# Moving steps of copies, relu, exponential, logarithm and products by one or two states in a selective-scan kernel

**Profiler page.** The page is one execution under the profiler, slowest core; times in us unless marked ns, Lnnn a source line. Parts: engine busy times, 40 slices in busy tenths (PEclk is TensorE's granted clock), DMA queues, the critical chain, the costliest instruction groups (busy, mean ns, idle before and its releaser), DMA issues.

```text
span 3008.7 us, 37589 instructions; the slowest of 8 cores (2985.8 to 3008.7 us)
## 1 busy us (share of the span) xinstructions
PE 2342.6 (78%) x10048; PEld 963.0 (32%) x10048; DVE 2641.0 (88%) x1584; ACT 2064.0 (69%) x2690; POOL 2454.5 (82%) x844
## 2 busy tenths in 40 slices
PE   5976888878776777777868788788768778778789
PEld 3432333333232233222323333333323333333334
DVE  5756999999979999999889999999798998898961
ACT  5756777777767777777667777777666666666641
POOL 5767998898869888888878888888688988888842
PEclk9988999999998888888889999999879999999899
DMA  8885222233233222222132223212252232232234
GB/s 228 220 225 163 65 58 64 70 85 71 57 78 116 71 70 70 64 69 61 60 137 67 70 70 99 70 57 67 84 179 74 92 102 74 91 102 81 77 104 134
DMA packets 158371, 285.55 MB, mean 95 GB/s; under 512 B 76559, under 2 KB 78991, under 8 KB 156824
## 3 DMA queue, kind: packets, MB, share of 16 engines
q1 hardware_dynamic: 154712, 260.08, 27.5%
q0 software_dynamic: 3456, 23.07, 5.2%
HBM read 235.00 MB, written 92.15 MB: 109 GB/s over the span
## 4 chain that ended last, share of the span: by engine, by line
PE 32%; DVE 29%; issue 18%; ACT 13%; POOL 5%; DMA 3%; DVEq 1%; SPq 1%; ACTq 0%; POOLq 0%
DVE hb L855 23%; PE psf L1196 9%; PE psf L1265 7%; ACT psf L1074 6%; PE psf L1310 5%; POOL pbf L1504 4%; PE psf L1251 3%; PE psf L1298 3%; DVE dl L820 2%; PE psf L1215 2%; ACT uc L981 1%; DVE yb L833 1%; ACT L1074 1%; ACT zr L962 1%; DMA lnx<-x_tm 1%
## 5 line engine op out<-in xcount | busy, mean ns | idle before, releaser
L1504 POOL TENSOR_TENSOR pbf<-wu,brep 128x2048 bf16<-128x2048 bf16 x512 | 2076.8, 4065 | 318.1 <-DVE hb L855 298.6
L855 DVE TENSOR_TENSOR_SCAN hb<-psf,hst,pbf 128x1024 bf16<-128x1024 f32 x768 | 1749.9, 2331 | 113.6 <-ACT psf L1074 103.5
L1074 ACT ACTIVATE psf<-dl,aneg 128x1024 f32<-128x1024 f32 x1024 | 1134.4, 1113 | 453.3 <-DVE hb L855 436.7
L1265 PE MATMUL psf<-hb,idb 128*128 128x512 bf16 x2048 | 595.7, 422 | 401.7 <-DVE hb L855 401.0
L855 DVE TENSOR_TENSOR_SCAN hb<-psf,pbf 128x1024 bf16<-128x1024 f32 x256 | 568.6, 2271 | 62.5 <-ACT psf L1074 40.1
L1251 PE MATMUL psf<-uc,wdt 128*128 128x512 bf16 x2032 | 513.1, 416 | 134.3 <-ACT uc L981 128.7
L1265 PEld LDWEIGHTS psf<-hb,idb 128*128 128x128 bf16 x2048 | 188.1, 105 | 765.4 <-issue 657.4
L1196 PE MATMUL psf<-xh,win 128*128 128x512 bf16 x1536 | 392.8, 402 | 11.0 <-ACT uc L981 9.8
L1251 PEld LDWEIGHTS psf<-uc,wdt 128*128 128x128 bf16 x2032 | 211.2, 106 | 431.1 <-issue 240.7
L1215 PE MATMUL psf<-upre,cdg 128*128 128x512 bf16 x1024 | 234.9, 382 | 0.1
L1196 PEld LDWEIGHTS psf<-xh,win 128*128 128x128 bf16 x1536 | 157.4, 103 | 221.5 <-issue 66.9
(11 more groups left out here) (100 smaller groups left out, 1753.2 us busy)
## 6 DMA issues: line engine op xcount, KB each, us to landing
wdt<-wdt_sp SPq DMA_DIRECT2D x64, 512.0 KB, 3.7
win<-win_sp SPq DMA_DIRECT2D x48, 512.0 KB, 3.5
lnx<-x_tm SPq DMA_DIRECT2D x44, 512.0 KB, 4.2
brep<-b_sp SPq DMA_DIRECT2D x32, 512.0 KB, 6.3
out_tm<-lnx SPq DMA_DIRECT2D x32, 512.0 KB, 2.8
yb_sp<-yb SPq DMA_DIRECT2D x63, 256.0 KB, 3.5
cdg<-cd_sp SPq DMA_DIRECT2D x48, 256.0 KB, 3.0
sz_sp<-zr SPq DMA_DIRECT2D x48, 256.0 KB, 2.7
```

The source lines that it names most:

```text
L855: h.tensor_tensor_scan(hb[:, m % 8, :], decays(m), pbf[:, m // 2 % 3, s % 2, :], 0.0 if c == 0 else hst[:, j, s:s + 1], ALU.mult, ALU.add) ...
L1074: h.activation(decays(m), dl[:, q % 2, :], AF.Exp, scale=aneg[:, q % NJ, s:s + 1]).then_inc(a_da, 1)
L1265: x = h.matmul(yps[:, p * HT:(p + 1) * HT], idb[:], hb[:, m % 8, p * HT:(p + 1) * HT], start=(s == 0), stop=False)
L1504: h.tensor_tensor(pbf[:, m // 2 % 3], wu[:, q % 2, None, :].broadcast_to([128, 2, TS]), brep[:, 2 * k:2 * k + 2, :], ALU.mult).then_inc(g_ ...
```

**Starting point.**

| what | value |
|---|---|
| median of 3 runs | 3011.45 us (3010.27 to 3084.87) |
| profiled execution, time | 3010.46 us |
| profiled execution, span of the slowest core | 3008.7 us (cores 2985.8 to 3008.7) |
| granted TensorE clock, mean of a core | 0.907 to 0.911 |
| VectorE busy | 2641.0 us (88%) |
| GpSimd busy | 2454.5 us (82%) |
| TensorE busy | 2342.6 us (78%) |
| ScalarE busy | 2064.0 us (69%) |
| scan L855 after ScalarE's decay L1074, waits of VectorE | 143.7 us in 102 waits |

**Reference program.**

```python
# x: (8, 4096, 1024); D_MODEL 1024, D_INNER 2048, D_STATE 16
xn  = layernorm(x)                                   # also the residual
xz  = (layernorm(xn) * ln_gamma + ln_beta) @ in_proj_w
u, z = split(xz, 2)                                  # 2048 channels each
u   = silu(depthwise_conv(u, conv_w, 4 taps, causal) + conv_b)
Bm  = (u @ x_proj_w)[..., 16:]
delta = softplus(u @ dt_proj_w + dt_proj_b)
A   = -exp(A_log)
# for each time step t: h = h * exp(delta*A) + (u*delta) * Bm ; y_t = h.sum(-1)
y   = (selective_scan(u, delta, A, Bm) + u * D_param) * silu(z)
s   = y @ out_proj_w + xn
g   = silu(tanh(xn @ weight @ aux_weight1 @ aux_weight2 + bias))
return x + s * g
```

**Patch.** The diff changes only the tables: the states at which pieces are issued. In every ordinary slot the second half's logarithm goes from state 9 to 10, the second half of the projection u from 13 to 12, and the first copy of z from 15 to 16. The second chunk has its first softplus step at 7 instead of 8 and its first u product at 10 instead of 11; the last chunk has its first softplus step at 9 instead of 7. In the 15th slots z is issued at 4 in both halves, and the relu goes to 8 and 10 (not in the first chunk). In the 16th slots the copies of u go from the state before the slot to state 0, the first half of the convolution as well in the first two chunks, the logarithm one state earlier, and the copies of the merged weights one state later. Some changed entries are overridden by another table or never used (x and xo of STEP, e and eo of LAST).

```diff
--- before.py
+++ after.py
@@ -26,39 +26,35 @@
 SY = (3, 6)
 LAG, Y0 = 1, 7
 STEP = {
-    "d": (4, 5), "rl": (6, 7), "ex": (7, 8), "ln": (8, 9), "dd": (9, 10),
+    "d": (4, 5), "rl": (6, 7), "ex": (7, 8), "ln": (8, 10), "dd": (9, 10),
     "e": (10, 11), "eo": (11, 12), "m": (10, 11), "mo": (11, 12),
-    "u": (12, 13), "uo": (13, 14), "z": (14, 15), "zo": (15, 16),
-    "v": (16, 17), "vs": (20,), "es": (20,), "zs": (20,),
-    "x": (7,), "xo": (9,), "g": (16,),
-}
+    "u": (12, 12), "uo": (13, 14), "z": (14, 15), "zo": (16, 16),
+    "v": (16, 17), "vs": (20,), "es": (20,), "zs": (20,), "x": (7,),
+    "xo": (8,), "g": (16,)}
 NEXT = {
-    "z": (4, 5), "zo": (5, 6), "e": (5, 6), "eo": (6, 7), "d": (6, 7),
-    "rl": (7, 9), "ex": (8, 10), "ln": (9, 11), "dd": (10, 12),
+    "z": (4, 4), "zo": (5, 6), "e": (5, 6), "eo": (6, 7), "d": (6, 7),
+    "rl": (8, 10), "ex": (8, 10), "ln": (9, 11), "dd": (10, 12),
     "u": (11, 12), "uo": (12, 13), "v": (13, 13), "vo": (14, 14),
-    "vs": (17,), "es": (17,), "zs": (17,),
-}
+    "vs": (17,), "es": (17,), "zs": (17,)}
 LAST = {
-    "u": (-2, -1), "uo": (-1, -1), "v": (-1, 0), "vs": (1,),
-    "x": (3,), "xo": (5,), "d": (6, 7), "rl": (8, 9), "ex": (9, 10),
-    "ln": (10, 11), "dd": (11, 12), "e": (12, 13), "eo": (13, 14),
-    "m": (12, 13), "mo": (13, 14),
-}
+    "u": (-2, -1), "uo": (0, 0), "v": (0, 0), "vs": (1,), "x": (3,),
+    "xo": (5,), "d": (6, 7), "rl": (8, 9), "ex": (9, 10), "ln": (9, 10),
+    "dd": (11, 12), "e": (14, 15), "eo": (13, 14), "m": (12, 13),
+    "mo": (14, 15)}
 MORE = [
     {"vs": (19,), "es": (19,), "zs": (19,), "uo": (13, 15)},
-    {"rl": (6, 8), "dd": (8, 9), "u": (11, 12)},
+    {"rl": (6, 8), "dd": (7, 9), "u": (10, 12)},
     {"vs": (19,), "es": (19,), "zs": (19,)},
-    {"g": (17,), "dd": (7, 10), "d": (4, 4)}]
+    {"g": (17,), "dd": (9, 10), "d": (4, 4)}]
 MNEXT = [
-    {"d": (6, 6), "rl": (7, 8), "ex": (8, 9), "ln": (9, 10),
-     "dd": (10, 11)},
-    {"rl": (6, 9), "g": (17,)},
-    {"dd": (9, 11)}]
+    {"d": (6, 6), "rl": (7, 8), "ex": (8, 9), "ln": (9, 10), "dd": (10, 11)},
+    {"rl": (8, 10), "g": (17,)},
+    {"dd": (9, 10)}]
 MLAST = [
-    {"z": (12, 14), "zo": (13, 15), "d": (5, 6), "eo": (14, 14),
+    {"z": (12, 12), "zo": (14, 16), "d": (5, 6), "eo": (14, 14),
      "rl": (9, 10)},
     {},
-    {"v": (0, 1), "xo": (4,), "ex": (8, 10), "x": (4,), "zs": (21,)}]
+    {"v": (0, 1), "xo": (5,), "ex": (8, 10), "x": (4,), "zs": (20,)}]
 OJ = {1: 2, 2: 2, 3: 1, 4: 2, 5: 1, 6: 2, 7: 2, 8: 1, 9: 2, 10: 1, 11: 2,
       12: 2, 13: 1, 14: 2, 15: 1}
 OF, OS = (9, 13), (11, 18)
```

**Outcome.** The kernel now needs 1.3% less time.

The changed kernel takes 2974.59 us (median of 4 runs; 2973.89 to 3063.99) where the kernel before takes 3012.08 us beside it. The ratio is 0.9871 with a 95% interval of 0.9843 to 0.9899, so it is faster by 37.5 us, 1.3% by the ratio. One execution in each set lies 2 to 3% higher, with the cores of a die at a lower granted clock; the ratio leaves those out.

What follows compares the result with a forecast made beforehand. The prediction took VectorE to bound the kernel wherever the scan runs, so that only its waits could shrink. Its terms, 6 + 7.5 + 6 - 3, about 17 us, took 3011 to 2994 us, with a range of 2972 to 3016 us.

Steps and rivals of the forecast that it cites:

- What bounds the kernel: Wherever the scan runs, VectorE bounds the kernel; no work is added or removed, so only VectorE's waits can shrink.
- The seams: 15th and 16th slots: 6 us from relus, 7.5 us from input copies, other moves within 6 us shared with ordinary slots.
- the relus of the second and third chunks: 15th slots: moving the second relu from state 9 to 10 lets the decay go first; 3 us each, 6 in all.
- the two copies of u: Three seams: copies of the convolution's input follow state 0's decay, so the scan's 2.57 us wait should go; 7.5 us.
- The ordinary slots: Mid-chunk: at most about 5 us per 200 us to win; put at 6 us together with the other seam moves.
- the smaller seam moves: Seams: z matmuls earlier and late weight-product copies, put at 6 us together with the ordinary slots.
- The last chunk: First softplus half leaves its bank after scan 9, not 7, delaying the first tanh product; 0.2 us in 16 slots, 3 us lost.
- The rival that the forecast named: Last chunk: later bank release delays both tanh halves about 1.9 us; 16 slots lose 30 us, near 3025 us; no separate chance.

**Why the prediction was right in its direction and wrong in its size.**

The forecast was 2994 us, 17 us faster and within 2%; measured were 2974.59 us against 3012.08 us, a ratio of 0.9871, 37.5 us faster. It is within 2%, and the time lies inside the forecast's range of 2972 to 3016 us, but the gain is more than twice the forecast one.

- **What bounds the kernel: right.** The forecast said that the scan on VectorE bounds it and that only VectorE's waits can shrink. Its waits for ScalarE's decays fell from 143.7 to 116.6 us, its busy time only from 2641.0 to 2635.6 us.
- **The main cause of the outcome: VectorE's scans wait less for their decays, in three places that add up.** With the 15th and 16th slots' entries alone, all 64 slots together took 13.7 us less; with the ordinary slots' entries alone 16.6 us less; with the last chunk's one entry alone 10.2 us less. The sum is 40.5 us, and the full change brings 40.6 us (2654.3 to 2613.7 us; sums of slot durations, each the median of eight cores). So each of the three can be judged by itself, though a set of entries also shifted the slots that it doesn't name by up to 2.6 us.
- **The seams: size nearly right, in part by luck.** The forecast counted 6 us for the relus of the second and third chunks that no longer hold up a decay and 7.5 us for the two copies of u that now follow a decay, and left some of another 6 us for the rest. The 15th and 16th slots became 17.1 us shorter. The waits that it named went: in the third chunk 3.30 us behind the relu, and in all three chunks the 2.56 or 2.57 us ahead of the 16th slot's first state. But part was given back, and moves that it hardly counted made up for it. The softplus step behind the third chunk's relu waits 1.83 us; the second chunk's 15th slot won 1.4 us where 3 us were counted; and on the slowest core the wait ahead of the 16th slot's third scan grew from 2.32 to 3.73 us in the second chunk and from 2.29 to 3.84 us in the third. On the other side the 15th slot of the first chunk, whose relu isn't moved, won 3.4 us, and of the entries changed there only that of z, issued earlier, acts ahead of the wait that went (no run moves z alone). In the third chunk waits later in the 16th slot, of 4.36, 0.71 and 0.42 us before, came down to one of 2.31 us.
- **The ordinary slots: the term was mis-sized.** The forecast read from a busy time of 195.03 of 200 us that little was to be had there, and put ordinary slots and the smaller seam moves at 6 us together. The ordinary slots alone won 14.1 us, and 15.9 us when only their entries were changed. The busy share gave a bound, about 5 us per 200 us, and over the 1663 us of 42 slots that bound is about 41 us; the forecast then didn't look at what stood ahead of the decays at the end of a slot. It was a copy of u ahead of the decay of state 15 and a copy of z ahead of that of the next slot's state 0, each waiting for TensorE. Moving only u won 4.8 us, and the waits ahead of state 15 fell from 5.2 us to nothing; moving only the z copy won 8.5 us, and the waits ahead of state 0 fell from 6.0 to 0.2 us.
- **The last chunk: the step failed, with the wrong sign.** The forecast said that taking the first softplus half later would delay the first tanh product and cost 3 us. Making this one move alone shortened the last chunk from 702.9 to 693.0 us. The first tanh product does start later, but it has time: what is waited for is the second, which waits for the second softplus half in either kernel. In the kernel before, TensorE stood 2.60 us between the two in the slot looked at, its granted clock over the second was 0.55, and the eight matmuls took 3.30 us; in the kernel after it stood 0.70 us, the clock was 1.00 and they took 1.89 us. The scan behind the tanh waited 3.87 and 2.47 us. That the clock is the cause, not VectorE's order or the bank's release, is shown by a kernel in which VectorE's steps stayed as before and only TensorE's first tanh product was issued one state later: it stood 0.35 us, took 1.89 us at a clock of 1.00, and the last chunk fell to 692.0 us.
- **How regular this is.** On the slowest core of the kernel before, 8 of the 15 slots with these two groups have a second group whose matmuls start 248 to 420 ns apart on average, after pauses of 2.00 to 2.69 us, and the scan behind waits 3.4 to 4.2 us; in five others the matmuls start 215 or 216 ns apart after a pause of 2.60 us, and the wait is 2.46 us. So such a pause doesn't always cost the clock. In the kernel after two slots have a slow second group (338 and 339 ns), with next to no pause ahead of it: there the pause, 2.40 us, lies ahead of the first group, which is slower as well (246 and 249 ns). With TensorE's first product issued one state later no slot has a slow group, again on the slowest core. The forecast saw the 2.00 us pause in its rows and read it as a wait for VectorE, not as a cause of slow matmuls, although the same line showed them: the eight took 2.64 us, against 1.89 us for the group ahead of them.
- **The rival that the forecast named**, tanh halves delayed by a whole product in the last chunk and 3025 us, did not come about: the scan's wait behind the tanh grew in two slots, from 2.46 to 3.3 us, and fell by 9.0 us over the chunk (49.0 to 40.0 us).

What stays open is a part of the 2.6 us that the ordinary slots win beyond the z copy's and u's moves taken singly. They lie in the third chunk, where u alone made the waits ahead of state 0 longer by 1.2 us; the rest is unexplained.

**What to carry to other kernels.**

On an in-order engine, look at what stands directly ahead of the instruction that the bounding engine waits for; a copy that waits for a third engine there can hold it up. Here moving one such copy behind by one step, with nothing else changed, won 8.5 us over 42 slots. Where the second of two matmul groups waits for another engine, try to issue the first late, close to the second: in this kernel the early one gained nothing, the second ran below full clock in 8 of 15 slots, and issuing the first one state later won 10.9 us. A small idle share per slot is still a large sum over all slots, so a forecast should multiply it out before it puts the term aside.

**What the runs showed of the hardware.**

In one slot TensorE lost its clock in a pause of about 2.5 us that came right behind a stretch at full clock: the granted clock was 1.00 over the first tanh product, 0.91 on average in the pause, and 0.55, near the lower of its two levels (1.2 of 2.4 GHz), over the second. In the same kernel, pauses of 2.60 us left the next matmuls at full speed in other slots, so one slot's trace doesn't tell for the next. Pauses of 0.35 to 0.73 us between the two groups left the second at 215 or 216 ns in every slot that has one, on the slowest core of each of the three kernels that issue them so.

The matmuls of 512 columns started 215 or 216 ns apart at full clock, and most of those in the slow group behind that pause 426 or 427 ns apart. The Trainium skill, "TensorE: Matmul & The Clock Gate", section "Wait — 56ns, not 53.3ns?", gives 215.7 and 426.7 ns for the two levels; this trace agrees with both.
